# Second convolution in equal portions, layer 2's second pass over three steps, and new places for limits, gate, stores and loads

## The chip, the cores and the metric

The kernel runs on one core of one Trainium2 chip. The metric is the time of one execution on the device, in microseconds; of several runs the median is taken.

## What is computed

Sixteen images of 16 channels by 256 by 256 in fp32 go through four layers, each of the form x = x + f(gn(x)), where gn is a group norm over pairs of channels of one image (eight groups).

```python
# layer 0: a circular 3x3 convolution of gn(x)
x = x + conv3x3_circular(gn(x), L0_weight)
# layer 1: every channel alone
n = gn(x)
f = mish(conv2d(n as 1-channel images, W1, b1))          # 4 features
top, bot = f[:, :, :128], f[:, :, 128:]
ker = conv2d(relu(conv2d(bot, Wred, bred)), Wspan, bspan) # 9 taps
ti  = (patches3x3(top) * ker).sum(taps)
out = mish(conv2d(concat(ti, roll(bot, -1, channels)), W2, b2))   # 64 -> 16, "second convolution"
gate = sigmoid(conv1d(mean(out), Weca))
x = x + n * gate
# layer 2: a 16x16 channel mix, leaky relu, scaled by its own min and max
y = leaky(einsum(gn(x), roll(w)) + b)
x = x + (y - min(y)) / (max(y) - min(y) + 1e-8)
# layer 3: gates per row from dot products with the other half's sums
u, v = split(gn(x), 2 halves of channels)
x = x + concat(step(u . sum(v)) * u, step(v . sum(u)) * v)
```

## The kernel before

All engines walk through the same order of phases, each with its own instruction list, tied by semaphores (`phases`): `middle(None, 0)`, then for every image i `features(i-1, i, i+1)` and `middle(i, i+1)`, then `late(15)`. In the bodies t is the image that finishes (layers 2 and 3), i the one in layer 1 and n the one that starts (layer 0).

An image lies in `xt` as 32 blocks of 8 rows (128 partitions: 8 rows by 16 channels); two images fit. The normalised layer-1 input goes out to a scratch tensor `normalised` (SP, L298) and comes back as shifted rows `rt` (POOL, `load_r`, L336, 16 DMAs a step).

`features` has 11 steps and a twelfth (d = 11) for what is left over. Step d takes two windows of rows. On TensorE a step is: `spans_conv1(i, d, 0)` (conv1 of this step for the bottom half, interleaved with the span matmuls, part 0, of step d-1), `second(.., 0)`, `spans_conv1(i, d, 1)` (conv1 for the top half, spans part 1), `second(.., 1)`, `reduce`, `second(.., 2)`. ScalarE evicts conv1 with Mish (`bottom`, `top`) and the reduce (`reduced`). VectorE multiplies the span sums (`inverted`, part 0 at L816, part 1 at L819); spans part 1 need the first product done, since both use PSUM banks 4 to 7. The result `ti` goes by SP into the ring `near_t` (16 slots, L268), the bottom half `fb` by POOL into the ring `near_b` (18 slots, L348). `inverted` of the next step waits until near_t's loads have landed. A slot is free again when the unit of the second convolution that reads it is done.

The second convolution (`conv2`) has 16 units of 6 taps, 96 passes of 8 matmuls each. Unit u sums in PSUM bank 2 + u % 2; ScalarE takes it out with Mish (`output`, L675). `pass_table` says which passes `second(t, i, d, part)` does. Before, the table counts per step and part:

```text
step      2      3      4      5      6      7      8      9      10     11     in middle
passes    0,3,3  0,3,3  4,4,4  0,3,3  4,4,4  0,3,3  4,4,4  0,3,3  4,4,4  0,3,3  12
```

Layer 2 is done on 16 pairs of blocks, twice (`layer2`, L598): a first pass for the extremes (`z_extremes`, L870 and L871) and a second pass (`again`) whose result ScalarE scales (`y_evicted`, L710) and VectorE makes leaky and adds (`y_added_up`: L900, L903, L906). POOL sums the pairs for layer 3 (`add_up`, L355). `limits` brings the extremes over the partitions (transpose L561, DVE L875 to L892, matmul L563). After the second pass come the statistics of layer 3 (`y_moments`, `groups_y`, `y_groups`), the sum of the other half (`swap`, `y_sums`), the dot products (`y_dots`, L933), the gates (`y_gates`) and the output (`out_half`: VectorE L947, ScalarE L716), which SP stores (`store_out`, 33 DMAs of 128 KB, `OUT_STEPS`). The next image's 32 loads are `load_x` (`X_STEPS`, L258); they wait for all stores. VectorE takes the moments of the new image in the step after (`x_moments`, L823).

`middle(t, n)` does layer 0 of image n in four groups (`layer0`, 192 matmuls each, evicted by `l0_evicted`, L691), the rest of conv2, the gate of layer 1 (`tail_pool`, `tail_logit`, `tail_gate`), the update of `xt` (L753), `tail_weights`, the first pass of layer 2, and for image n the normalised input (L760).

Of the kernel before, what the change touches and what calls it, by code (L numbers as in the profile page):

```python
# [9 lines left out]
BLOCKS = SIDE // BLOCK  # L10
# [19 lines left out]
OUT_STEPS = {4: range(0, 11), 5: range(11, 22), 6: range(22, 33)}  # L30
X_STEPS = {7: range(0, 6), 8: range(6, 11), 9: range(11, 16)}
# [19 lines left out]
def pass_table():  # L51

    table, done = {}, 0
    for d in range(STEPS + 1):
        ready = TAPS * sum(last_window(u) // 2 + 2 <= d for u in range(UNITS))
        for part in range(PARTS):
            upto = done + -(-(ready - done) // (PARTS - part)) if part or ready - done > TAPS else done
            table[d, part] = [(k // TAPS, k % TAPS) for k in range(done, upto)]
            done = upto
    rest = [(k // TAPS, k % TAPS) for k in range(done, UNITS * TAPS)]  # L60
    return table, rest

# [4 lines left out]
def build(nc, x, consts, n_scr, out):  # L67
# [7 lines left out]
    with ctx:  # L75
# [163 lines left out]
        def y_pairs(d, part):  # L239

            return range(8 * d + (0, 2, 5)[part], 8 * d + (2, 5, 8)[part]) if d < 2 else ()
# [72 lines left out]
        def _(pool):  # L314
# [74 lines left out]
        def _(pe):  # L389
# [75 lines left out]
            def conv2(i, u, k):  # L465
                bank = psum[:, 2 + u % 2, :]
                if k == 0:
# [5 lines left out]
                    need(pe, c_used, i * UNITS + u - 1)  # L473
# [43 lines left out]
            def second(t, i, d, part):  # L517
                if t is not None:
                    for k in y_pairs(d, part):
                        layer2(t, k, 1)  # L520
                    if d == 2 and part == 0:
                        pe.wait_ge(y_used, (t + 1) * PAIRS)
                    if d == 2 and part == 1:
                        groups_y(t)
                    if d == 2 and part == 2:
                        swap(t)
                    if d == 3 and part == 0:
                        pe.wait_ge(vs_made, t + 1)
                for u, k in PASSES[d, part]:
                    conv2(i, u, k)  # L530

# [9 lines left out]
            def features(t, i, n):  # L541
                for d in range(STEPS + 1):
                    spans_conv1(i, d, 0)
                    if t is not None and d == 0:
                        limits(t)
# [11 lines left out]
            def limits(t):  # L557
                layer2(t, PAIRS - 2, 0)
                layer2(t, PAIRS - 1, 0)
                pe.wait_ge(ext_ready, t + 1)  # L560
                nc.tensor.transpose(small_l[0:2, 8:8 + P], ext[:, :], ident[:, :]).then_inc(ext_turned, 1)  # L561
                pe.wait_ge(ext_wide, t + 1)
                nc.tensor.matmul(small_l[:, 0:2], ext_r[:, :], ident[0:2, 0:2], start=True, stop=True).then_inc(lim_ready, 1)  # L563
                pe.wait_ge(coef2_ready, t + 1)
# [582 lines left out]
```

## Time and profile before

| | |
|---|---|
| median of 3 runs | 5567.52 us (5562.06 to 5572.44) |
| the profiled execution | 5566.11 us, its span 5564.3 us |
| granted TensorE clock, mean | 0.901 of full speed |
| TensorE matmul busy | 4495.4 us, 81% |
| POOL / VectorE / ScalarE busy | 2531.8 / 2485.0 / 2084.6 us |
| DMA | 821.65 MB, mean 148 GB/s |

The times are those of one core. Busy time counts the engines' own work; what an engine waits for is told apart from it by the semaphores. A granted clock of 0.5 means that TensorE ran at 1.2 instead of 2.4 GHz. The kernel repeats one pattern for the 16 images, so one image is read in detail.

### The profile page before, as it was taken

How to read it: one execution, taken by the hardware profiler on the slowest of the kernel's cores; microseconds unless marked ns; L12 is line 12 of the kernel's file. 1: busy time of each engine (PE TensorE's matmuls, PEld its weight loads, DVE VectorE, ACT ScalarE, POOL GpSimd, SP SyncE). 2: the span in 40 equal slices, each digit the busy share in tenths (PEclk: the TensorE clock that was granted, in tenths of full speed). 3: DMA queues.
4: the chain of work that ended last, by engine and by line, in shares of the span. 5: the costliest groups of instructions: out<-in, count | busy, mean ns of one | idle time of the engine just before them, and what ended most of it. 6: DMA issues, size and time to landing. Idle time of an engine off the chain costs nothing. (4 is left out here: it accounts for less than half of the span.)

```text
span 5564.3 us, 174536 instructions
## 1 busy us (share of the span) xinstructions
PE 4495.4 (81%) x78352; PEld 1783.7 (32%) x78352; DVE 2485.0 (45%) x4434; ACT 2084.6 (37%) x2465; POOL 2531.8 (45%) x4107
## 2 busy tenths in 40 slices
PE   4887879788788887888879788887888878888794
PEld 1332323333233332333323233332333323333231
DVE  2246253362634537254362534626345263453725
ACT  2334244342433424344343443424334243343432
POOL 3517346173642726436164452735527255271641
PEclk8998989899898998989989898898989989899897
DMA  4635637355573645736356373554736457273561
GB/s 128 176 105 163 173 104 210 106 164 155 137 201 90 189 121 154 205 92 200 98 161 195 105 206 111 161 155 125 211 92 175 134 141 204 84 204 105 157 178 33
DMA packets 592615, 821.65 MB, mean 148 GB/s; under 512 B 146752, under 2 KB 477312, under 8 KB 591872
## 3 DMA queue, kind: packets, MB, share of 16 engines
q0 software_dynamic: 222720, 471.08, 31.0%
q1 hardware_dynamic: 369152, 339.40, 21.5%
q8 instruction: 620, 10.16, 0.8%
q14 instruction: 123, 1.01, 0.1%
HBM read 400.40 MB, written 134.78 MB: 96 GB/s over the span
## 5 line engine op out<-in xcount | busy, mean ns | idle before, releaser
L336 POOL DMA_DIRECT2D rt<-normalised x2688 | 1519.2, 574 | 310.5 <-DMA normalised<-near_t 260.9
L438 PE MATMUL psum<-ft,wab 32*32 32x512 f32 x33792 | 1618.0, 624 | 20.8 <-DVE ti L816 16.4
L411 PE MATMUL psum<-rt,w 30*32 30x512 f32 x11264 | 1029.3, 646 | 650.3 <-DVE ti L816 503.5
L485 PE MATMUL psum<-near_t,w 128*32 128x512 f32 x5760 | 1402.2, 596 | 4.0 <-issue 3.7
L485 PE MATMUL psum<-near_b,w 128*32 128x512 f32 x5664 | 1405.2, 596 | 0.0
L348 POOL DMA_DIRECT2D near_b<-fb x1056 | 579.4, 563 | 1355.6 <-PE psum L485 1221.7
L438 PEld LDWEIGHTS psum<-ft,wab 32*32 32x32 f32 x33792 | 744.4, 107 | 506.5 <-issue 347.1
L816 DVE TENSOR_TENSOR ti<-psum,qt 128x2048 f32<-128x2048 f32 (+1 forms) x176 | 385.6, 2191 | 1042.9 <-PE psum L438 939.1
L651 ACT ACTIVATE ft<-psum,bcol 128x1024 f32<-128x1024 f32 (+1 forms) x352 | 378.5, 1075 | 1160.0 <-PE psum L411 1157.9
L598 PE MATMUL psum<-xt,wls 128*128 128x512 f32 x1024 | 656.7, 759 | 112.2 <-ACT yt L710 34.5
L819 DVE TENSOR_TENSOR ti<-psum,ti 128x2048 f32<-128x2048 f32 (+1 forms) x176 | 386.3, 2195 | 688.0 <-PE psum L438 687.0
L485 PEld LDWEIGHTS psum<-near_t,w 128*32 128x32 f32 x5760 | 320.4, 109 | 879.9 <-issue 840.8
L662 ACT ACTIVATE fb<-psum,bcol 128x1024 f32<-128x1024 f32 (+1 forms) x352 | 378.3, 1075 | 582.9 <-PE psum L411 581.7
L411 PEld LDWEIGHTS psum<-rt,w 30*32 30x32 f32 x11264 | 248.8, 108 | 1025.7 <-DVE ti L816 411.5
L670 ACT ACTIVATE qt<-psum,bcol 128x2048 f32<-128x2048 f32 (+1 forms) x176 | 332.6, 1890 | 424.1 <-PE psum L423 424.1
L589 PE MATMUL psum<-xt,w0s 32*32 32x512 f32 x12192 | 448.3, 615 | 38.2 <-ACT xt L691 35.1
L355 POOL TENSOR_TENSOR acc<-acc,xt 128x512 f32<-128x512 f32 x256 | 366.7, 1432 | 230.9 <-DVE xt L906 220.8
L598 PEld LDWEIGHTS psum<-xt,wls 128*128 128x128 f32 x1024 | 202.3, 228 | 525.4 <-issue 343.0
L675 ACT ACTIVATE psum<-psum,bcol 128x512 f32<-128x512 f32 x256 | 169.5, 662 | 530.3 <-PE psum L485 444.0
L988 DVE BATCH_NORM_STATS2 bn<-xt 128x6 f32<-128x512 f32 x256 | 158.1, 681 | 442.4 <-ACT xt L691 442.4
L485 PEld LDWEIGHTS psum<-near_b,w 128*32 128x32 f32 x5664 | 302.4, 108 | 4.7 <-issue 2.6
L375 POOL TENSOR_TENSOR gexp<-euler,glog 128x1 f32<-128x1 f32 x16 | 8.8, 550 | 632.6 <-DVE glog L847 632.6
(122 smaller groups left out, 3955.0 us busy)
## 6 DMA issues: line engine op xcount, KB each, us to landing
rt<-normalised POOLq DMA_DIRECT2D x2688, 120.7 KB
near_b<-fb POOLq DMA_DIRECT2D x1056, 128.0 KB
near_t<-ti SPq DMA_DIRECT2D x1040, 128.0 KB
xt<-x_dram SPq DMA_DIRECT2D x512, 128.0 KB
normalised<-near_t SPq DMA_DIRECT2D x496, 129.0 KB, 2.8
out_dram<-xt SPq DMA_DIRECT2D x496, 128.0 KB, 4.5
out_dram<-xt SPq DMA_DIRECT2D x16, 112.0 KB, 4.7
normalised<-near_t SPq DMA_DIRECT2D x16, 96.8 KB, 2.4
```

What stands on the lines that cost most here:

```text
L336: pool.dma_start(rt[32 * g:32 * g + 30, 2 * (t % 2) + s % 2, half, 0:GROUPS * PAD - 2], bass.AP(src.tensor, src.offset, [[ROW_N, 10], [1, ...
L348: pool.dma_start(near_b[:, at, 1:SIDE + 1], fb[t % 2][slot::4, :, s % 2, :]).then_inc(nb_loaded[t % 2], 16)
L355: nc.gpsimd.tensor_tensor(acc[:, :].rearrange("p (b w) -> p b w", w=SIDE), acc[:, :].rearrange("p (b w) -> p b w", w=SIDE), blocks(t, 2 * ...
L411: done = nc.tensor.matmul(psum[32 * g:32 * g + 32, a, 0:SIDE * n], w1[row:row + 30, kind, :], rt[row:row + 30, 2 * (t % 2):2 * (t % 2) + n ...
L438: done = nc.tensor.matmul(psum[32 * c:32 * c + 32, 4 + g, 0:SIDE * n], wab[32 * g:32 * g + 32, int(n == 1), part, dx, :], ft[t % 2][32 * g ...
L485: last = nc.tensor.matmul(bank[rows:rows + 32, :], w2[:, kind, tap, :], ring[:, at:at + 2, dx:dx + SIDE], start=(k == 0), stop=(k == TAPS ...
L589: last = nc.tensor.matmul(dst, weight, xt[row:row + 32, at:at + 2, dx:dx + SIDE], start=begin, stop=end)
L598: nc.tensor.matmul(psum[:, 2 + k % 2, :], wls[:, :], blocks(t, 2 * k, 2), start=True, stop=True).then_inc((z_summed, y_summed)[again], 1)
L651: nc.scalar.activation(ft[t % 2][:, 2 * turn:2 * turn + 2, 0:n, 1:SIDE + 1], psum[:, 0:2, 0:SIDE * n].rearrange("p a (s w) -> p a s w", w= ...
L662: nc.scalar.activation(fb[t % 2][:, 2 * turn:2 * turn + 2, 0:n, :], psum[:, 0:2, 0:SIDE * n].rearrange("p a (s w) -> p a s w", w=SIDE), AC ...
L816: V.tensor_tensor(dst, src, qt[:, :, 0:n, :], ALU.mult).then_inc(ab_mult, 1)
L819: V.tensor_tensor(dst, src, dst, ALU.add).then_inc(ti_made, 1)
```

## The change

Nothing in what is computed changes, and no instruction is added or dropped but for waits; the order changes, on all engines.

- Passes of conv2: per step and part 0,0,3 in step 2; 2,2,2 in step 3; 3,3,3 in steps 4 to 10; 4,4,0 in step 11; 16 in `middle`, all after group 0 of layer 0. Units 0 and 1 both use bank 2, later ones bank 3 - u % 2.
- Second pass of layer 2: pairs 0 to 3 in step 0 (parts 1 and 2), 4 to 9 in step 1, 10 to 15 in step 2. Pairs from 10 on use bank 3 alone. POOL's sums, 6, 7 and 3 in steps 0 to 2 before, are 3, 5, 5 and 3 in steps 0 to 3.
- Layer 3: statistics and swap in step 3 (before step 2), dots in steps 4 and 5 (before 3), output halves in step 5 (VectorE) and 6 (ScalarE; before 3 and 4).
- Stores: 17 and 16 in steps 6 and 7 (before 11 each in 4, 5, 6). Loads: 16 and 16 in steps 8 and 9 (before 12, 10, 10 in 7, 8, 9).
- POOL: the ring loads of step d-1 come after the row loads of step d+1 (before: those of step d after the row loads of step d+1).
- Limits: the last two first-pass pairs leave `limits`; the transpose stands between the two conv1 turns of step 0, the rest after the second.
- Middle: gate after group 0 and 1 of layer 0, statistics of layer 2 in group 2, first-pass pairs 0 to 3 in group 3, the other twelve after it. ScalarE updates `xt` in portions of 4, 5 and 7 pairs after groups 1, 2 and 3 (before 6 and 10 after groups 2 and 3).

```diff
-OUT_STEPS = {4: range(0, 11), 5: range(11, 22), 6: range(22, 33)}
-X_STEPS = {7: range(0, 6), 8: range(6, 11), 9: range(11, 16)}
+OUT_STEPS = {6: range(0, 17), 7: range(17, 33)}
+X_STEPS = {8: range(0, 8), 9: range(8, 16)}
+ADD_STEPS = {0: range(0, 3), 1: range(3, 8), 2: range(8, 13), 3: range(13, 16)}
+Y_STEPS = {0: (0, 0, 2, 4), 1: (4, 6, 8, 10), 2: (10, 12, 14, 16)}
...
+    upto = {(2, 2): 3, (3, 0): 5, (3, 1): 7, (3, 2): 9, (STEPS, 0): 76, (STEPS, 1): 80}
+    for d in range(4, STEPS):
+        for part in range(PARTS):
+            upto[d, part] = 9 * (d - 3) + 3 * (part + 1)
...
+def unit_bank(u):
+    return 2 if u < 2 else 3 - u % 2
+
+
+def y_bank(k):
+    return 2 + k % 2 if k < 10 else 3
...
             def features(t, i, n):
                 load_r(i, 0)
-                for d in range(STEPS):
+                for d in range(STEPS + 1):
                     if d + 1 < STEPS:
                         load_r(i, d + 1)
-                    if t is not None and d < 3:
-                        for k in (range(0, 6), range(6, 13), range(13, 16))[d]:
+                    if d > 0:
+                        near_bottom(i, d - 1)
+                    if t is not None and d in ADD_STEPS:
+                        for k in ADD_STEPS[d]:
                             add_up(t, k)
-                        if d == 2:
+                        if d == 3:
                             rstd(t, 3, tvt)
-                    near_bottom(i, d)
...
-                    if d == 2 and part == 0:
-                        pe.wait_ge(y_used, (t + 1) * PAIRS)
-                    if d == 2 and part == 1:
-                        groups_y(t)
-                    if d == 2 and part == 2:
-                        swap(t)
-                    if d == 3 and part == 0:
+                    if (d, part) == (4, 1):
                         pe.wait_ge(vs_made, t + 1)
                 for u, k in PASSES[d, part]:
                     conv2(i, u, k)
+                if t is not None:
+                    if (d, part) == (3, 0):
+                        pe.wait_ge(y_used, (t + 1) * PAIRS)
+                        groups_y(t)
+                    if (d, part) == (3, 2):
+                        swap(t)
...
-            def limits(t):
-                layer2(t, PAIRS - 2, 0)
-                layer2(t, PAIRS - 1, 0)
+            def extremes_turned(t):
                 pe.wait_ge(ext_ready, t + 1)
                 nc.tensor.transpose(small_l[0:2, 8:8 + P], ext[:, :], ident[:, :]).then_inc(ext_turned, 1)
...
+            def limits_conv1(t, i):
+                conv1_ready(i, 0, 1, 0)
+                for c in range(GROUPS):
+                    for a in range(2):
+                        conv1(i, 0, 1, 0, a, c)
+                extremes_turned(t)
+                conv1_ready(i, 0, 1, 1)
+                for c in range(GROUPS):
+                    for a in range(2):
+                        conv1(i, 0, 1, 1, a, c)
+                limits(t)
...
             def middle(t, n):
                 for g in range(4):
-                    if n is not None:
-                        layer0(n, g, 0)
-                    if t is not None and g == 3:
-                        group_stats(t, 2, small_t, mvt, (0,))
-                    if n is not None:
-                        layer0(n, g, 1)
-                    if t is not None:
-                        if g < 2:
-                            for u, k in REST[g * len(REST) // 2:(g + 1) * len(REST) // 2]:
-                                conv2(t, u, k)
-                        if g == 2:
-                            tail_logit(t)
+                    for part in range(2):
+                        if n is not None:
+                            layer0(n, g, part)
+                        if t is not None:
+                            if (g, part) == (0, 1):
+                                for u, k in REST:
+                                    conv2(t, u, k)
+                            if (g, part) == (1, 0):
+                                tail_logit(t)
+                            if (g, part) == (2, 0):
+                                group_stats(t, 2, small_t, mvt, (0,))
+                            if g == 3:
+                                layer2(t, 2 * part, 0)
+                                layer2(t, 2 * part + 1, 0)
+                if n is not None:
+                    group_stats(n, 1, small_h, mvh, (0,))
...
-                    if d == 4 and part == 0:
+                    if d == 6 and part == 0:
                         out_half(t)
...
-                        for k in ((), (), range(0, 6), range(6, PAIRS))[g]:
+                        for k in ((), range(0, 4), range(4, 9), range(9, PAIRS))[g]:
...
+                    if t is not None and g == 3:
+                        for k in range(4):
+                            z_extremes(t, k)
                     if n is not None:
                         l0_moments(n, g)
```

## Rows read from the trace of the kernel before

**Rows 1.** The head of the page: span, and busy time by engine

```profile
span 5564.3 us, 174536 instructions
...
PE 4495.4 (81%) x78352; PEld 1783.7 (32%) x78352; DVE 2485.0 (45%) x4434; ACT 2084.6 (37%) x2465; POOL 2531.8 (45%) x4107
```

**Rows 2.** Busy time by stage, image 6: length, engines (instructions), clock, DMA share, GB/s

```profile
2045.35:2087.20 41.85, 39.76 (x896) 16.49 (x892) 9.99 (x27) 12.92 (x18) 1.25 (x2) 1.00 0.01 3
2087.20:2116.25 29.05, 18.46 (x33) 5.81 (x33) 21.53 (x41) 18.76 (x20) 5.31 (x9) 0.84 0.55 154
2116.25:2133.76 17.51, 11.57 (x43) 3.41 (x43) 5.81 (x25) 3.00 (x3) 14.18 (x25) 0.60 0.80 215
2133.76:2167.39 33.63, 28.74 (x381) 10.48 (x380) 29.57 (x38) 20.90 (x22) 25.20 (x33) 0.94 0.39 102
2167.39:2196.22 28.83, 19.48 (x346) 7.98 (x345) 18.25 (x24) 7.20 (x6) 26.61 (x36) 0.82 0.57 156
2196.22:2215.94 19.72, 15.43 (x340) 6.12 (x336) 15.08 (x53) 7.20 (x7) 11.13 (x20) 1.00 0.63 173
2215.94:2240.79 24.85, 21.98 (x394) 8.51 (x390) 13.03 (x35) 15.72 (x25) 14.33 (x24) 0.93 0.57 168
2240.79:2258.58 17.79, 15.42 (x346) 6.75 (x342) 4.58 (x2) 7.21 (x7) 11.13 (x20) 1.00 0.96 251
2258.58:2279.17 20.59, 20.59 (x388) 7.60 (x384) 4.58 (x2) 7.98 (x9) 13.23 (x24) 1.00 0.88 267
2279.17:2317.56 38.39, 36.02 (x736) 14.99 (x732) 11.05 (x7) 15.18 (x16) 24.34 (x44) 1.00 0.86 227
2317.56:2347.42 29.86, 17.31 (x341) 6.58 (x337) 9.64 (x10) 7.20 (x7) 6.67 (x12) 0.77 0.59 164
2347.42:2367.58 20.16, 20.16 (x394) 8.92 (x390) 8.36 (x9) 5.42 (x9) 3.77 (x7) 1.00 0.49 161
2367.58:2379.94 12.36, 11.36 (x300) 7.85 (x296) 3.37 (x7) 1.50 (x5) 0.71 (x1) 1.00 0.14 47
```

**Rows 3.** PE timeline: start, length, what, count, idle time before and its releaser

```profile
2079.95 1.47 PE L589 MATMUL psum<-xt,w0s 32*32 32x512 f32 x33 [1.90 <-ACT xt L691]
...
2151.23 1.13 PE L598 MATMUL psum<-xt,wls 128*128 128x512 f32 x2
...
2179.94 1.02 PE L411 MATMUL psum<-rt,w 30*32 30x512 f32 x1 [8.08 <-DVE ti L816]
...
2247.63 0.61 PE L411 MATMUL psum<-rt,w 30*32 30x512 f32 x1 [2.37 <-DVE ti L816]
...
2334.58 1.05 PE L411 MATMUL psum<-rt,w 30*32 30x512 f32 x1 [12.55 <-DVE ti L816]
```

**Rows 4.** DVE timeline, step 9

```profile
2332.23 2.29 DVE L816 TENSOR_TENSOR ti<-psum,qt 128x2048 f32<-128x2048 f32 x1 [7.66 <-DMA near_t<-ti]
```

**Rows 5.** Timeline of SP, steps 8 and 9, DMA issues

```profile
2297.78 12.85 SPq L258 DMA_DIRECT2D xt<-x_dram  x12
2311.73 7.40 SPq L268 DMA_DIRECT2D near_t<-ti  x6
```

**Rows 6.** Groups of instructions by line: busy us, mean ns, idle before

```profile
L355 POOL TENSOR_TENSOR acc<-acc,xt 128x512 f32<-128x512 f32 x256 | 366.7, 1432 | 230.9 <-DVE xt L906 220.8
...
L906 DVE SCALAR_TENSOR_TENSOR xt<-yt,cst,xt 128x512 f32<-128x512 f32 x256 | 246.5, 963 | 0.6
L900 DVE SCALAR_TENSOR_TENSOR yt<-yt 128x512 f32<-128x512 f32 x256 | 224.2, 876 | 115.3 <-ACT yt L710 113.8
...
L903 DVE BATCH_NORM_STATS2 bn<-xt 128x6 f32<-128x512 f32 x256 | 174.5, 682 | 0.0
```

**Rows 7.** Timeline of POOL, step 8

```profile
2298.91 8.92 POOL L336 DMA_DIRECT2D rt<-normalised  x16
```

**Rows 8.** Timeline of ScalarE, step 4

```profile
2221.48 7.96 ACT L716 ACTIVATE xt<-xt,obi,osc 128x256 f32<-128x256 f32 x16
```

**Rows 9.** The source view of L298 (stores to the scratch), its last line

```profile
DMA to landing us min/median/max: 1.9/2.7/6.6
```

More of the change, by code:

```diff
@@ L51, in pass_table @@
 def pass_table():
+    upto = {(2, 2): 3, (3, 0): 5, (3, 1): 7, (3, 2): 9, (STEPS, 0): 76, (STEPS, 1): 80}
+    for d in range(4, STEPS):
+        for part in range(PARTS):
+            upto[d, part] = 9 * (d - 3) + 3 * (part + 1)
     table, done = {}, 0
     for d in range(STEPS + 1):
-        ready = TAPS * sum(last_window(u) // 2 + 2 <= d for u in range(UNITS))
         for part in range(PARTS):
-            upto = done + -(-(ready - done) // (PARTS - part)) if part or ready - done > TAPS else done
-            table[d, part] = [(k // TAPS, k % TAPS) for k in range(done, upto)]
-            done = upto
+            end = upto.get((d, part), done)
+            assert end <= TAPS * sum(last_window(u) // 2 + 2 + (part == 0) <= d for u in range(UNITS))
+            table[d, part] = [(k // TAPS, k % TAPS) for k in range(done, end)]
+            done = end
     rest = [(k // TAPS, k % TAPS) for k in range(done, UNITS * TAPS)]
     return table, rest
+def unit_bank(u):
+    return 2 if u < 2 else 3 - u % 2
+def y_bank(k):
+    return 2 + k % 2 if k < 10 else 3
 PASSES, REST = pass_table()
@@ L239, in y_pairs @@
         def y_pairs(d, part):
-            return range(8 * d + (0, 2, 5)[part], 8 * d + (2, 5, 8)[part]) if d < 2 else ()
+            return range(Y_STEPS[d][part], Y_STEPS[d][part + 1]) if d in Y_STEPS else ()
         block = ctx.enter_context(nc.Block())
@@ L465, in conv2 @@
             def conv2(i, u, k):
-                bank = psum[:, 2 + u % 2, :]
+                bank = psum[:, unit_bank(u), :]
                 if k == 0:
@@ L542, in features @@
                 for d in range(STEPS + 1):
-                    spans_conv1(i, d, 0)
                     if t is not None and d == 0:
-                        limits(t)
+                        limits_conv1(t, i)
+                    else:
+                        spans_conv1(i, d, 0)
                     if n is not None and d == STEPS:
@@ L596, in layer2 @@
                 else:
-                    need(pe, y_used, t * PAIRS + k - 1)
-                nc.tensor.matmul(psum[:, 2 + k % 2, :], wls[:, :], blocks(t, 2 * k, 2),
+                    need(pe, y_used, t * PAIRS + (k - 1 if k < 10 else k))
+                nc.tensor.matmul(psum[:, y_bank(k) if again else 2 + k % 2, :], wls[:, :], blocks(t, 2 * k, 2),
                                  start=True, stop=True).then_inc((z_summed, y_summed)[again], 1)
@@ L618, in middle @@
                     tail_bias(t)
-                    layer2(t, 0, 0)
-                    layer2(t, 1, 0)
-                if n is not None:
-                    group_stats(n, 1, small_h, mvh, (0,))
-                if t is not None:
-                    for k in range(2, PAIRS - 2):
+                    for k in range(4, PAIRS):
                         layer2(t, k, 0)
             def late(t):
+                extremes_turned(t)
                 limits(t)
@@ L929, in y_sums, with y_dots @@
                 dve.wait_ge(vs_made, t + 1)
-            def y_dots(t, half):
-                for at in range(HALF * half, HALF * half + HALF):
+            def y_dots(t, begin, end):
+                for at in range(begin, end):
                     last = V.scalar_tensor_tensor(out=junk[at % 8].rearrange("p (b w) -> p b w", b=1), in0=blocks(t, at, 1), scalar=gm3[:, 0:1],
@@ L1012, in middle @@
                 if t is not None:
-                    for k in range(2, PAIRS):
+                    tail_bias(t)
+                    for k in range(4, PAIRS):
                         z_extremes(t, k)
@@ L1022, in late @@
                 y_sums(t)
[L1023 to L1024 removed]
+                y_dots(t, 0, BLOCKS)
                 y_gates(t)
```

42 lines of the change are left out of this document (20 added, 22 removed).

## The prediction

> **What bounds the kernel now.** I read the page first. TensorE is the busiest engine at 81% of the span; no other passes 45% [rows 1]. So I ask where TensorE is idle, and where it runs at half clock. For that I cut one image (number 6, from its first layer-0 matmul to that of image 7, 334.6 us) into stages [rows 2]. In what follows "step d" is pass d of `features`; in rows 2 the first layer 0 is followed by the end of the middle, conv1 of step 0 with the limits, the rest of steps 0 and 1, and then steps 2 to 11, one row each (7 and 8 in one). Duration less PE busy is idle time: 58.3 us over the image. It is in few places: 10.6 before step 0, 5.9 in the limits, 4.9 in steps 0 and 1, 9.4 in step 2, 2.4 in each odd step, 12.6 in step 9. The clock is low next to the large ones: 0.60, 0.82 and 0.77. A step's second half waits each time for DVE's first product (L816) [rows 3]: 2.37 us where nothing is put between the halves, 8.08 in step 2, 12.55 in step 9.
>
> Two causes lie behind that. In step 2 DVE still has layer-2 pairs ahead of L816. In step 9 L816 itself waits 7.66 us for the near_t ring load of step 7 [rows 4], which stands on SP's queue behind 12 loads of the next image: they took 12.85 us to issue, the ring loads 7.40, and they landed 13 us after the last of them was issued [rows 5]. DMA engines are 0.85 to 0.96 busy in steps 5 to 8 and 0.59 in step 9 [rows 2].
>
> **Prices.** Steps 5 and 6 differ by six conv2 passes (6 against 12) and by 5.17 us of PE busy, so a pass is 0.86; an even step with none would be 20.59 - 12 x 0.86 = 10.2. A step with 9 passes is 10.2 + 7.8 = 18.0, and its three passes of 2.6 between the halves just cover the wait of 2.4 [rows 2, 3]. A layer-2 pair on PE is 1.0 (1.13 with its tail) [rows 3]. On DVE a second-pass pair is 0.88 + 0.68 + 0.96, less the overlap of one start with the end before it, 0.08 three times: 2.3. POOL's sum of a pair is 1.43 [rows 6]. Sixteen row loads cost POOL 8.92 [rows 7]; the out_half on ScalarE 7.96 [rows 8].
>
> **The change, stage by stage (us of one image, before -> after).**
>
> *Layer 0: 41.85 -> 49.6.* All 16 remaining passes now follow group 0 (12 before): +3.4. Groups 1 and 2 have no passes behind them, so PE waits for the eviction twice instead of once (1.90 each, I take 2.2 for one more) [rows 3]. Two layer-2 pairs stand inside group 3: +2.1.
>
> *To conv1: 29.05 -> 28.2.* The chain is evictions, moments, n_coef, normalising, stores, row loads. Two pairs less on DVE ahead of n_coef gain 2.4, but extremes 2 and 3 stand ahead of the last moments and give 1.4 back. Twelve first-pass pairs run beside this chain; their DVE part (12 x 1.3) ends some 4 us before conv1 could start, so the two pairs that were done after conv1 are now free.
>
> *Limits: 17.5 -> 7.5.* Leave: two first-pass pairs, two second-pass pairs, the wait for DVE between them. Stay: two conv1 turns at half clock, 2.0 each, one wait of 1.4, and some 2.1 for transpose, matmul and coefficients.
>
> *Rest of steps 0 to 2, up to step 3: 33.63 + 28.83 = 62.5 -> 52.5.* This is DVE-bound. The first eviction is 6.4 us in (conv1 and `top` ahead of it, 4.4, pairs and activation), then 16 x 2.3 = 36.8, then four products of 2.3: 52.4. Before, DVE was done at about 46.7 of these 62.5, and PE then had still 15.8 of its own work that now goes on meanwhile or later. Six passes move out; three stay.
>
> *Step 3: 19.7 -> 23.0.* The statistics of layer 3 now wait here: PE reaches them at 6.2 and DVE is ready at 8.5 (2.3 idle). POOL is late next: its order is row loads, ring loads of step 2 (whose last needs unit 0, done only in part 1), then the last three sums, 4.3 us; they end at about 21.9. The swap behind them ends the step.
>
> *Step 4: 24.85 -> 18.0; step 5: 17.8 -> 18.0; step 6: 20.6 -> 23.3.* The half output is no longer on ScalarE in step 4 but in step 6, where `top` stands behind it: 5.6 + 7.96 + 1.1 = 14.7, needed at 10.5, so 4.2 idle and about 1 us of slow clock. That is moved, not removed. DVE's dots are spread so that L816 is no longer late.
>
> *Steps 7 and 8: 38.4 -> 38.0; step 9: 29.86 -> 21.0; step 10: 20.2 -> 18.0; step 11: 12.4 -> 13.1.* I take 18.0 each and add 2 and 3 us for ring loads behind stores. Step 11 gains two passes and loses its 1.0 idle.
>
> *Ring loads behind row loads (POOL):* near_b of step d lands in step d+1 at about +18, and `bottom` of step d+2 needs it at 18 + 1.2. Hidden, by 1 to 2 us; without this cover each even step would pay.
>
> Sum: 49.6 + 28.2 + 7.5 + 52.5 + 23.0 + 18.0 + 18.0 + 23.3 + 38.0 + 21.0 + 18.0 + 13.1 = 310.2, against 334.6: 24.4 saved.
>
> Fourteen such images give 342. The first has no second pass beside it; I give it 17 (the step-9 wait and three of 2.4). The last loads no next image, so its step 9 has nothing to lose: 24.4 - 8.9 = 15.5. Together 374. The profiled execution took 5566.1 (span 5564.3); 5566.1 - 374 = 5192. The median of the runs is 1.4 above it: 5194, say 5195.
>
> **DMA, the cost that the trace does not show.** 33 stores now leave in steps 6 and 7 (before 4, 5, 6), 32 loads in steps 8 and 9 (before 7, 8, 9). Below: a ring load in a calm queue lands about 2.7 us after its issue, the median of the scratch stores (1.9 to 6.6) [rows 9]; the last one of an odd step is issued when the step after it ends, and is wanted 4.5 later: no wait. Above: the 13 us of rows 5. In steps 6 to 9 the demand is 65 big transfers plus four steps' own, about 22 MB in 72 us, 305 GB/s, where step 6 had 267 at 0.88 busy [rows 2]. That says some waiting. But the loads now fall where POOL has few row loads left (step 10's eight, then none), and there the loads went well: the ring loads of step 8 did not make DVE wait. I take 5 us an image, nearer the lower end, since no stage with stores made L816 wait.
>
> **Rivals.**
> 1. *The ring-load wait stays.* For: rows 4 and 5, and the higher demand. Against: steps with stores only have no such wait. Once an image (12.6 and 1.9 slow clock, less the 5 taken): 14.9 saved, 14 x 14.9 + 32 = 241, 5325. Twice: 0.4 saved, 5530, hardly a change.
> 2. *Slower: ring slots come free too late.* Units are now finished later, and the last near_t pair of odd steps is released only by the last pass of the next step, 4.5 us before L816 wants it. If it lands after 13.6 us, as with loads in the queue, four steps (5, 7, 9, 11) wait 9 us each, 36 against 24.4: 15 x 12 = 180 slower, 5745. It decides from 10.6 us on. Against: near_t after stores did not delay L816.
> 3. *The change of order does not pay in steps 0 to 2*, because DVE and POOL slow each other and the single bank of pairs 10 to 15 serialises PE and ScalarE: 62.5 -> 60. Then 17 saved: 5300.
>
> **Numbers.** Forecast 0.60, with its own range 5110 to 5310 (17 to 30 us an image; rival 3 is its upper end, 0.1 of it). Ring wait once 0.20, twice 0.05. Slots too late 0.06. Better than 5110: 0.05; the rest between. The range 5110 to 5400 leaves out the doubled wait, the slots and the very good case. Faster by over 0.2% (11 us, about what measuring this kernel can tell) 0.91, within it 0.02, slower 0.07.
>
> **What would show it.** Layer-0 to layer-0 near 310. Idle before the second half: none in steps 4, 5, 7, 8, 10; about 2 in step 3's statistics and 3 before the swap; 4 inside step 6; under 4 in steps 8 and 9. Conv1 of step 0 with no layer-2 work behind it. L816 waiting for near_t in more than one step, or for more than 5 us, makes the prediction wrong; so does a second pass longer than 53 us.

## The result, and the profile after

The changed kernel takes 5412.65 us (median of 4 runs, 5390.73 to 5414.5), the kernel before 5566.5 us (median of 4); ratio 0.9714, 95% interval [0.9687, 0.9741]. It is faster by 2.9%. Forecast were 5195 us and a range of 5110 to 5400: the sign is right, the gain is 154 us instead of 372, and the time lies outside the range.

The head of the page of the changed kernel, and of its chain of waits one line. They answer to [rows 1].

```profile
span 5412.5 us, 174539 instructions
...
PE 4516.4 (83%) x78352; PEld 1767.4 (33%) x78352; DVE 2486.0 (46%) x4434; ACT 2079.4 (38%) x2465; POOL 2536.0 (47%) x4107
...
PE 55%; DMA 13%; DVE 10%; ACT 7%; SPq 6%; POOL 4%; issue 3%; DVEq 0%; ACTq 0%; POOLq 0%
```

The work is the same and TensorE is busy for 21 us more (4516.4 against 4495.4), so what fell is idle time. DMA has 13% of the chain. The page of the kernel before follows its chain over 1% of the span only, so this share has no counterpart; the waits have one. The view of waits (engine and line that wait, whom for, us in total, times, longest) of the changed kernel:

```profile
DVE ti L846 <- DMA near_t<-ti: 798.1, 100, 14.2
...
PE psum L426 <- DVE ti L846: 198.9, 100, 6.3
...
ACT fb L692 <- DMA near_b<-fb: 58.8, 19, 4.1
```

L846 is the first product, L816 before. It waited for near_t loads 16 times and 103.8 us in the kernel before, once an image; now 100 times, six or seven an image. Not all of DVE's wait costs TensorE time. The conv1 matmuls behind it wait 198.9 us in all, where they waited 503.5 us for L816 before: TensorE's waits for the first product fell, but what is left of them is now mostly a wait for ring loads.

The stages of the same image 6 in the changed kernel (columns as in [rows 2]; here steps 7 and 8 have a row each, and steps 0 and 1 too):

```profile
1988.70:2041.05 52.35, 47.86 (x939) 20.63 (x935) 12.56 (x31) 15.03 (x21) 1.25 (x2) 0.93 0.02 5
2041.05:2070.54 29.49, 18.12 (x33) 6.04 (x33) 22.19 (x45) 16.64 (x17) 5.29 (x9) 0.84 0.56 158
2070.54:2079.20 8.66, 4.74 (x35) 1.08 (x36) 2.08 (x16) 2.23 (x2) 7.63 (x14) 0.50 0.83 221
2079.20:2091.71 12.51, 10.85 (x73) 2.62 (x73) 3.73 (x5) 5.85 (x6) 8.59 (x14) 0.62 0.55 132
2091.71:2109.40 17.69, 16.10 (x300) 6.90 (x301) 16.26 (x20) 10.70 (x12) 15.74 (x27) 1.00 0.59 159
2109.40:2137.58 28.18, 21.38 (x324) 6.85 (x324) 23.18 (x24) 12.15 (x13) 27.54 (x34) 0.94 0.56 169
2137.58:2159.55 21.97, 18.89 (x349) 7.48 (x345) 8.60 (x14) 7.09 (x7) 16.86 (x28) 0.92 0.50 153
2159.55:2177.61 18.06, 18.06 (x362) 6.73 (x361) 12.61 (x41) 7.22 (x7) 15.66 (x29) 1.00 0.91 217
2177.61:2197.59 19.98, 18.11 (x371) 7.47 (x367) 14.36 (x46) 7.98 (x9) 11.15 (x20) 1.00 0.72 166
2197.59:2220.65 23.06, 19.64 (x370) 7.50 (x366) 6.34 (x8) 14.83 (x23) 16.07 (x29) 0.93 0.81 177
2220.65:2243.96 23.31, 19.59 (x365) 7.19 (x361) 4.58 (x2) 7.98 (x9) 8.94 (x18) 0.93 0.85 229
2243.96:2264.26 20.30, 19.42 (x377) 8.31 (x373) 4.58 (x2) 7.20 (x7) 14.38 (x26) 1.00 1.05 289
2264.26:2285.12 20.86, 18.09 (x365) 6.83 (x361) 8.71 (x10) 7.98 (x9) 4.31 (x8) 1.00 0.77 218
2285.12:2302.69 17.57, 17.57 (x371) 8.07 (x367) 8.76 (x10) 4.64 (x7) 2.17 (x4) 1.00 0.64 199
2302.69:2316.51 13.82, 13.00 (x311) 6.67 (x307) 5.57 (x11) 2.39 (x7) 2.33 (x4) 1.00 0.29 94
```

Set beside the sum of the prediction:

```text
stage              before   forecast   after   after - forecast
layer 0             41.85     49.6     52.35     +2.7
to conv1            29.05     28.2     29.49     +1.3
limits              17.51      7.5      8.66     +1.2
rest of 0, 1, 2     62.46     52.5     58.38     +5.9
step 3              19.72     23.0     21.97     -1.0
step 4              24.85     18.0     18.06     +0.1
step 5              17.79     18.0     19.98     +2.0
step 6              20.59     23.3     23.06     -0.2
steps 7 and 8       38.39     38.0     43.61     +5.6
step 9              29.86     21.0     20.86     -0.1
step 10             20.16     18.0     17.57     -0.4
step 11             12.36     13.1     13.82     +0.7
sum                334.6     310.2    327.8     +17.6
```

A step with nothing late costs 18.06, as worked out. In steps 5 to 9 the first product begins late. To follow one case, note how the steps are counted: the ring loads near_t of step d are issued during TensorE's step d + 1, and the first product in TensorE's step d + 2 waits for them. Here are the near_t loads of step 4, issued in step 5, and the product that waits for them in step 6. The timelines of the changed kernel for SP, POOL, DVE and PE, one fence each:

```profile
2193.51 5.04 SPq L282 DMA_DIRECT2D near_t<-ti  x6
```

```profile
2194.70 9.56 POOL L350 DMA_DIRECT2D rt<-normalised  x16
```

```profile
2205.87 2.29 DVE L846 TENSOR_TENSOR ti<-psum,qt 128x2048 f32<-128x2048 f32 x1 [6.52 <-DMA near_t<-ti]
```

```profile
2208.22 1.06 PE L426 MATMUL psum<-rt,w 30*32 30x512 f32 x1 [3.42 <-DVE ti L846]
```

SP's six ring loads are issued up to 2198.55, POOL starts its 16 row loads 1.2 us after the first of them, and the last ring load lands just before 2205.87, 7.8 us after its issue began. That stretch has no output stores. TensorE's wait of 3.42 us is the whole idle time of step 6 in this image (23.06 less 19.64). In the kernel before, the two bursts stood apart. Two steps further on in its image 6, for example, the row loads were issued from 2280.10 to 2289.0 and SP's ring loads (near_t of step 6) from 2292.81, after them:

```profile
2280.10 8.92 POOL L336 DMA_DIRECT2D rt<-normalised  x16
```

There the last ring load landed 2.1 us after its issue. The same loads of step 6 in the changed kernel, with row loads issued from 1.2 us after the first of them, landed after 7.5 us. The busy time from the first ring load's issue to the last landing, for step 4 in the changed kernel and for step 6 in the kernel before (columns as in [rows 2]):

```profile
2193.51:2205.87 12.36, 11.29 (x219) 4.59 (x214) 5.77 (x19) 7.61 (x11) 11.70 (x20) 1.00 0.91 200
```

```profile
2292.81:2299.19 6.38, 6.38 (x138) 2.81 (x140) 0.00 (x0) 3.67 (x4) 1.86 (x4) 1.00 0.58 191
```

The DMA engines are 0.91 busy in the first and 0.58 in the second.

The trace has the landing of nearly every DMA. The medians over images 1 to 14, last issue of a step's near_t loads to its last landing, in us (worked out from the semaphore events):

```text
near_t of step      0    1    2    3    4    5    6    7     8    9
before             4.7  3.4  2.3  2.3  2.2  3.0  2.2  13.9  2.1  3.2
after              4.7  3.0  3.1  7.7  7.1  7.1  6.7  6.8   3.9  3.6
last issue, before 6.2  5.7  5.5  5.7  5.5  5.8  6.4  9.2   5.5  5.6   (after the second product began)
last issue, after  7.0  5.9  5.8  6.5  5.5  6.9  5.9  6.6   5.7  6.2
```

So the long landing of step 7's loads is gone, and five landings of about 7 us, of steps 3 to 7, have come. The last issue is about 1 us later than before in steps 0, 3 and 5, and 0.6 in step 9. Relative to the first ring load, the row loads begin about 2 us before it in steps 3, 5 and 7 and 1.2 us after it in steps 4 and 6 (medians, changed kernel). In the kernel before they begin 5.9 to 7.8 us after it in steps 1 to 7, about when the ring loads have landed. In step 4 only one near_b load is issued between the first ring load and its last landing, so near_b cannot be what slows it. Step 0 had the long landing already before, 4.7 us, and there row loads were issued up to 1.5 us after the first ring load: the trace of before held a case of what came.

### The profile page after: what moved, and what is told of

Its sections match the earlier page's. It is cut to its first block, busy times and chain, and to the rows that moved or that the text cites. A ratio compares the mean times of both kernels' runs of the same rounds, so it can differ in the third digit from the quotient of the medians.

```text
span 5412.5 us, 174539 instructions
## 1 busy us (share of the span) xinstructions
PE 4516.4 (83%) x78352; PEld 1767.4 (33%) x78352; DVE 2486.0 (46%) x4434; ACT 2079.4 (38%) x2465; POOL 2536.0 (47%) x4107
## 4 chain that ended last, share of the span: by engine, by line
PE 55%; DMA 13%; DVE 10%; ACT 7%; SPq 6%; POOL 4%; issue 3%; DVEq 0%; ACTq 0%; POOLq 0%
PE psum L500 18%; PE psum L453 13%; DMA near_t<-ti 9%; PE psum L617 8%; PE psum L426 7%; DVE ti L846 4%; PE psum L628 4%; POOL rt L350 3%; PE psum L438 3%; SPq L312 3%; ACT xt L746 2%; SPq L282 2%; DMA normalised<-near_t 2%; DMA near_b<-fb 1%; ACT xt L721 1%
## 5 line engine op out<-in xcount | busy, mean ns | idle before, releaser
L500 PE MATMUL psum<-near_t,w 128*32 128x512 f32 x5760 | 1432.8, 603 | 21.4 <-ACT psum L705 16.1
L500 PE MATMUL psum<-near_b,w 128*32 128x512 f32 x5664 | 1437.4, 604 | 1.7 <-issue 1.7
L426 PE MATMUL psum<-rt,w 30*32 30x512 f32 x11264 | 1033.3, 650 | 390.6 <-DVE ti L846 198.9
L453 PEld LDWEIGHTS psum<-ft,wab 32*32 32x32 f32 x33792 | 729.8, 106 | 570.1 <-issue 384.4
L846 DVE TENSOR_TENSOR ti<-psum,qt 128x2048 f32<-128x2048 f32 (+1 forms) x176 | 385.9, 2193 | 1085.8 <-DMA near_t<-ti 798.1
L628 PE MATMUL psum<-xt,wls 128*128 128x512 f32 x1024 | 613.7, 709 | 96.0 <-ACT yt L740 62.6
L617 PE MATMUL psum<-xt,w0s 32*32 32x512 f32 x12192 | 475.5, 655 | 74.5 <-ACT xt L721 73.0
L628 PEld LDWEIGHTS psum<-xt,wls 128*128 128x128 f32 x1024 | 185.6, 213 | 511.8 <-issue 346.8
L930 DVE SCALAR_TENSOR_TENSOR yt<-yt 128x512 f32<-128x512 f32 x256 | 244.2, 954 | 177.8 <-ACT yt L740 176.5
L500 PEld LDWEIGHTS psum<-near_b,w 128*32 128x32 f32 x5664 | 305.0, 110 | 10.1 <-issue 8.1
```

Source lines behind the costliest of these rows:

```text
L426: done = nc.tensor.matmul(psum[32 * g:32 * g + 32, a, 0:SIDE * n], w1[row:row + 30, kind, :], rt[row:row + 30, 2 * (t % 2):2 * (t % 2) + n ...
L453: done = nc.tensor.matmul(psum[32 * c:32 * c + 32, 4 + g, 0:SIDE * n], wab[32 * g:32 * g + 32, int(n == 1), part, dx, :], ft[t % 2][32 * g ...
L500: last = nc.tensor.matmul(bank[rows:rows + 32, :], w2[:, kind, tap, :], ring[:, at:at + 2, dx:dx + SIDE], start=(k == 0), stop=(k == TAPS ...
L617: last = nc.tensor.matmul(dst, weight, xt[row:row + 32, at:at + 2, dx:dx + SIDE], start=begin, stop=end)
L628: nc.tensor.matmul(psum[:, y_bank(k) if again else 2 + k % 2, :], wls[:, :], blocks(t, 2 * k, 2), start=True, stop=True).then_inc((z_summe ...
L846: V.tensor_tensor(dst, src, qt[:, :, 0:n, :], ALU.mult).then_inc(ab_mult, 1)
```

## The experiments

Two theories. **A, contention:** POOL's new order puts the row loads into the time of SP's ring loads, which then land late. **B, slots:** the even distribution finishes units later, so the last ring loads are issued late. Each run stands against the kernel before on the same chip (ratio with 95% interval). That kernel's own median was 5567.08 us beside e1 to e4, 5580.36 beside e5 to e7 and 5572.33 beside e8 to e10, so kernels of different groups are compared by their ratios. The table gives for each kernel the mean time from the reduce of one step to that of the next (over images 1 to 14, from the trace), and the mean from layer 0 to layer 0.

```text
                 layer 0  reduce   reduce to reduce, steps 0-1 ... 9-10                    10 to
                 ends     of 0                                                            layer 0  image
before            42.3    99.1   20.6 29.0 20.8 24.1 19.6 19.8 19.3 20.5 30.4 19.8   16.5   339.5
after             51.7    97.8   18.0 22.6 26.3 18.4 22.8 23.9 21.4 20.2 21.0 18.1   17.4   328.0
e1 rows wait      50.4    97.0   17.9 23.2 26.2 18.3 18.1 26.2 18.0 20.5 21.2 28.9   16.5   332.1
e2 18 slots       51.2    97.9   18.0 22.2 26.9 18.3 21.7 24.6 21.5 19.7 20.4 18.2   16.8   326.2
e3 before, order  42.5    99.3   20.5 29.2 23.8 25.1 20.3 24.2 21.4 24.6 22.0 19.7   16.5   346.6
e4 old order      50.9    97.5   17.9 23.4 26.3 28.7 22.5 34.5 18.0 29.2 23.2 24.8   16.7   362.8
e5 e2 and wait    51.4    98.3   17.9 22.8 26.6 18.3 18.0 25.3 20.6 20.0 20.7 18.0   17.1   323.6
e6 output split   51.6    98.5   18.0 23.4 25.8 18.3 22.6 20.0 23.3 20.3 20.9 18.2   17.0   326.1
e7 old middle     46.2    93.1   17.9 22.5 26.3 18.3 22.8 23.8 22.2 20.6 20.6 18.1   16.9   322.9
e8 e6 and e7      46.5    93.7   18.0 22.9 25.8 18.2 22.9 20.4 22.7 20.8 20.2 18.1   17.1   321.0
e9 e8 and e5      45.8    92.8   17.9 23.3 27.1 18.3 18.0 18.9 21.4 22.3 19.6 18.1   16.8   314.5
e10 wait for 8    45.9    92.8   17.9 23.4 27.2 18.3 18.0 19.4 19.1 31.7 19.4 18.4   17.2   322.7
```

**e1: row loads wait for the ring loads.** From step 6 on.

```diff
             def load_r(i, d):
                 t = i * STEPS + d
                 need(pool, f_summed, 4 * (t - 1))
+                if d >= 6:
+                    pool.wait_ge(nt_loaded[(t - 3) % 2], LANDED[0][t - 3])
```

> The changed kernel with one wait more on POOL: from step 6 on, the row loads of a step begin only when the near_t ring loads issued three steps before have landed. Theory A (contention: ring loads and row loads now start together, so ring loads of steps 3 to 7 land 7.1 us after the last issue instead of 2.2 to 3.0): landing goes back to 2 to 4 us, L846's waits for near_t fall from 798 us in all to under 350, and some 5 us an image are saved: 5335 us, if the row loads still come in time. Theory B (slots: the last ring loads are released too late by the second convolution): the landing time after issue is not the point, the new wait only delays rows: 5412 or more.

5447.52 us, ratio 0.9777 [0.9743, 0.9811]: no gain, somewhat slower than the changed kernel. The waits:

```profile
POOL rt L352 <- DMA near_t<-ti: 637.1, 70, 14.8
...
DVE ti L848 <- DMA near_t<-ti: 342.8, 53, 13.9
...
ACT fb L694 <- DMA near_b<-fb: 256.3, 71, 6.6
```

The mechanism came out as A says: near_t of steps 3, 4 and 5 lands after 2.1, 4.1 and 2.1 us, L848's wait falls to less than half, and the time from the reduce of step 4 to that of 5 is 18.1 instead of 22.8. The total did not: near_b is issued behind the held-back rows, so ScalarE waits for it (256.3 us), and the rows slide into the stores, so that SP gets its ring loads of step 8 out 8.8 us after the product instead of 2.3 and they land after 7.2; the time from 9 to 10 is 28.9. The long landings went where the new wait acts, and the gain I expected from it (5335 us) did not come: theory A had the mechanism and not the price.

**e2: 18 slots.** near_t gets two slots more (the zeros for the borders now lie in `vs`, to make room).

```diff
-RING_T, RING_B = 16, 18
+RING_T, RING_B = 18, 18
-        n_stage = near_t[:, :, :].rearrange("p (a b) w -> p a b w", a=N_SLOTS)
+        n_stage = near_t[:, 0:16, :].rearrange("p (a b) w -> p a b w", a=N_SLOTS)
-        zero = sb("zero", [P, 129])
+        zero = vs[:, 0:129]
```

> The changed kernel with 18 instead of 16 slots in near_t, so that its last loads never wait for the second convolution. Theory B: L846's waits fall to nearly nothing, about 9 us an image saved, 5270 us. Theory A: last issues of odd steps come 1 us earlier (5.5 instead of 6.5 us after the product), landing stays near 7 us; 1 us in each of 3 or 4 steps, 5370 us, between 5360 and 5412.

5378.0 us, ratio 0.9662 [0.9625, 0.9698]. The last issue of odd steps is back at 5.5 us, landing stays at 6.4 to 7.6, and the wait is still there:

```profile
DVE ti L846 <- DMA near_t<-ti: 704.4, 94, 13.6
```

The late issues of B exist, and removing them is worth little: 34 us between the medians, 1.8 us in the mean image, and the intervals of the two ratios overlap. B's 5270 us did not come; A's number (5360 to 5412) holds.

**e3: the order alone, in the kernel before.** Only POOL's loop in `features` is changed, as in the change; the sums stay in their old steps.

```diff
-                for d in range(STEPS):
+                for d in range(STEPS + 1):
                     if d + 1 < STEPS:
                         load_r(i, d + 1)
+                    if d > 0:
+                        near_bottom(i, d - 1)
...
-                    near_bottom(i, d)
```

> The kernel before with one part of the change alone: POOL issues the near_b loads of a step behind the row loads of two steps later. Theory A: the row loads move into the time of the near_t loads, whose landing rises from 2.2 to some 7 us in steps 3 to 6; the step's first product is late by about 2 us in four or five steps, so slower than before by 5 to 8 us an image: 5650. Theory B: no slot comes later, so no change, 5566.

5698.68 us, ratio 1.0238 [1.0204, 1.0272]: this part alone costs 2.4%. Landing of near_t rises to 8.5, 8.3, 6.7, 8.0, 7.9, 7.8 and 7.8 us in steps 1 to 7, where no slot comes later than before. The view of waits has L817 (L816 before) at

```profile
DVE ti L817 <- DMA near_t<-ti: 840.9, 81, 14.7
```

against 103.8 us. The old long landing of step 7's loads, 13.9 us, falls to 7.8 here too, and step 9 shortens from 30.4 to 22.0: the row loads no longer stand beside the x loads in full. So the order is the cause of both, the gain in step 9 and the loss in the others. TensorE's waits for the product are in all no longer than before (414.9 us for L817 against 503.5). In steps 4, 6 and 8 it is the second convolution that waits, 2.7 to 3.2 us a step: 29 of these 37 waits end 0.2 us after a landing of near_t, 8 end with near_b.

**e4: the changed kernel with the old order.**

```diff
-                for d in range(STEPS + 1):
+                for d in range(STEPS):
                     if d + 1 < STEPS:
                         load_r(i, d + 1)
-                    if d > 0:
-                        near_bottom(i, d - 1)
...
+                    near_bottom(i, d)
```

> The changed kernel with POOL's old order (near_b of step d directly behind the row loads of step d+1). Theory A: near_t lands in 2 to 4 us again in the steps where row loads run earlier or later; but near_b's last pair waits for a unit that is done in part 1 of the next step, so row loads start late, at about +14 of a step, and take 9 us: conv1 waits for rows in even steps, 5 us each. Together 5400 to 5500. Theory B: waits for near_t stay at 50 us an image, and row waits come on top: 5500 or more.

5961.77 us, ratio 1.0706 [1.0667, 1.0745], far above A's range; B had set no upper bound. L845's waits for near_t do fall, to 359.0 us (A was right there and B wrong), but the time from reduce to reduce is 28 to 34 us from step 3 to 4, 5 to 6 and 7 to 8: near_b's last pair waits for a unit that is now done in the middle of the next step, and everything else on POOL stands behind it. In steps 6 and 8 TensorE waits 7.9 and 8.8 us for the row loads, and conv1 starts 0.2 us after the last has landed; in step 3 the swap waits 8.6 us for POOL's sums. With the new distribution the new order is needed; with the old distribution it is a loss. I had this wait at 5 us a step and it is about 10.

A's short landings did not come back either: near_t of steps 2, 3 and 4 lands after 8.1, 7.8 and 5.9 us. The late row loads still run beside them (from 0.5 us before the first ring load in step 2, 4.9 before in step 3, 2.3 after in step 4). Only step 5's loads, where the last row load was issued 2.2 us before the first ring load, land after 2.6.

**e5: 18 slots, and the wait for the rows of steps 6 and 7 alone.** e2 with `if d in (6, 7)` in e1's line.

> The 18-slot kernel of e2, and the wait of e1 for the row loads of steps 6 and 7 alone, where no stores are pending. Contention theory: near_t of steps 3 and 4 lands in 2 to 4 us, the two steps around them take 18 us as in e1 instead of 21.3 and 19 to 21, about 4 us an image saved against e2: 5320 us. Rival: the row loads only move into the near_t loads of the next step or hold back near_b, for which ScalarE then waits (256 us in e1), so nothing is gained: 5378 or more.

5331.81 us, ratio 0.9569 [0.954, 0.9597]: 1% better than e2. near_t of steps 3 and 4 lands after 2.1 and 3.5 us, and the time from reduce 4 to 5 is 18.0 instead of 21.7. No stores are pending in these steps; e10 shows what the same wait does where they are.

**e6: ScalarE's output instructions spread over step 6.**

```diff
-                    if d == 6 and part == 0:
-                        out_half(t)
+                    if d == 6:
+                        out_half(t, (16, 20, 26)[part], (20, 26, 32)[part])
```

> The changed kernel with ScalarE's 16 output instructions of step 6 given out over its three parts (4, 6, 6) in place of all in part 0. If the delay of top behind out_half is what makes step 6 the longest of steps 4 to 8 (24.1 us from reduce to reduce, predicted 4.2 idle and 1 of slow clock), 4 to 5 us an image go: 5345 us. Rival: L846 waits for near_t in that step anyway and the time is only moved: over 5395.

5384.23 us, ratio 0.9634 [0.9591, 0.9676]. The time from reduce 5 to 6 falls from 23.9 to 20.0, as large as expected, but the next grows from 21.4 to 23.3, so half of it is given back. In that step TensorE waits 0.8 us longer for the first product and 0.9 us for `bottom`, for which it did not wait before. TensorE's idle time in step 6 of the changed kernel is in the mean 2.4 us behind `top`, which the output delays, and 1.7 us behind the first product; here the 2.4 is gone and 1.5 is left. What remains of the gain is 1.9 us in the mean image, 27 us in all (45 by the ratios), instead of 67.

**e7: the middle of before.** Passes of conv2 8 and 8 after groups 0 and 1 of layer 0, the gate after group 2, pairs 0 and 1 and then 2 to 15 of the first pass after layer 0; the same on ScalarE and VectorE. On TensorE:

```diff
-                            if (g, part) == (0, 1):
-                                for u, k in REST:
-                                    conv2(t, u, k)
-                            if (g, part) == (1, 0):
-                                tail_logit(t)
...
+                        if g < 2:
+                            for u, k in REST[g * len(REST) // 2:(g + 1) * len(REST) // 2]:
+                                conv2(t, u, k)
+                        if g == 2:
+                            tail_logit(t)
...
-                    for k in range(4, PAIRS):
+                    for k in range(2, PAIRS):
                         layer2(t, k, 0)
```

> The changed kernel with the middle of before (conv2's last passes 8 and 8 after groups 0 and 1 of layer 0, gate in group 2, first-pass pairs 0, 1 before and 2 to 15 after the statistics), limits and steps as changed. If the new middle costs what the prediction missed (the second wait for layer-0 evictions with its slow clock, pairs inside group 3, a 5.0 us wait for the statistics), layer 0 ends 4 to 6 us earlier, conv1 starts at about 75 instead of 80 us of an image, 5 us an image saved: 5340 us. Rival: the extremes of 14 pairs after n_coef end too late and the limits wait for them, so no gain or a loss: 5410 to 5440.

5352.07 us, ratio 0.9584 [0.9563, 0.9605]. Layer 0 ends after 46.2 instead of 51.7 us, and 4.7 of these 5.5 are still there at the first reduce. This part of the change loses by 1.3%, more than any other part that was taken back alone; the new limits, which are kept here, do not need it. First stages of image 6 of this kernel (layer 0, to conv1, limits):

```profile
1963.27:2010.04 46.77, 44.69 (x934) 18.99 (x930) 9.99 (x27) 12.82 (x18) 1.25 (x2) 0.96 0.02 6
2010.04:2039.15 29.11, 20.39 (x37) 6.10 (x36) 24.44 (x46) 18.76 (x20) 5.30 (x9) 0.88 0.56 156
2039.15:2048.33 9.18, 2.90 (x36) 1.01 (x37) 2.62 (x20) 2.23 (x2) 8.12 (x15) 0.69 0.87 232
```

The extremes of 14 pairs fit beside the chain to conv1: the limits are 9.2 against 8.7.

**e8, e9, e10: together.** e8 is e6 and e7. e9 is e8 with e5's slots and wait. e10 is e9 with `if d in (6, 7, 8)`.

> The changed kernel with the edits of e6 (ScalarE's output in three parts) and e7 (middle of before) together. If the two costs are independent, their gains add: 1.3% and 0.8% against the changed kernel's ratio of 0.9714 give 0.950, 5300 us. If the ring loads bound all of steps 4 to 8, the gain of e6 is lost again: 0.958 as in e7.

5304.7 us, ratio 0.9511 [0.9488, 0.9535]: the gains add.

> e8 with the 18 slots and the wait for the row loads of steps 6 and 7 (e5). Contention theory: near_t of steps 3 and 4 lands in 2 to 4 us, 1.4% less than e8: ratio 0.937, 5225 us. If the faster steps only push the row loads into the stores: as e8.

5205.18 us, ratio 0.9343 [0.9318, 0.9368]. It beats both kernels, 6.6% under the one before. Steps 4 to 8 of its image 6:

```profile
2072.03:2090.05 18.02, 18.02 (x361) 6.69 (x360) 12.56 (x39) 7.21 (x7) 11.71 (x21) 1.00 0.79 196
2090.05:2108.07 18.02, 18.02 (x365) 6.74 (x361) 14.37 (x46) 7.98 (x9) 12.55 (x22) 1.00 0.61 169
2108.07:2130.05 21.98, 19.80 (x377) 7.52 (x373) 6.41 (x8) 12.47 (x19) 16.51 (x30) 0.92 0.70 201
2130.05:2151.35 21.30, 19.59 (x365) 6.38 (x361) 4.58 (x2) 10.23 (x15) 10.68 (x21) 1.00 1.01 271
2151.35:2174.01 22.66, 19.62 (x376) 8.11 (x373) 4.58 (x2) 7.20 (x7) 14.36 (x26) 0.92 0.95 267
```

Two steps have no idle time at all; what is left over 18 stands in steps 6 to 8.

> e9 with the wait for the row loads of step 8 as well. In e1, where step 8's rows waited too, near_t of step 5 landed in 2.05 us but ScalarE's bottom then waited for near_b in the step with the output. With the output spread, step 6 should take 18 to 20 us and 2 us an image be gained: 5200 us. Rival: near_b, issued behind the rows, is late for bottom of step 7, and the rows run into the stores: 5 us an image slower than e9, 5300 us.

5298.26 us, ratio 0.9507 [0.9476, 0.9538]. The rival holds. near_t of step 5 lands after 2.5 us and the time from 6 to 7 is 19.1, but the rows then run with the stores, SP gets its next ring loads out 7 us after the product, and they land after 11.1: the time from 7 to 8 is 31.7.

## Why the prediction was wrong

**What bounds the kernel, and the waits of before: right.** The wait in step 2 and the one behind x loads in step 9 went; step 9 came out at 20.9 against 21.0. A step of nine passes is 18.06 where nothing is late. Step 6 came out at 23.1 against 23.3. The sum had 4.2 us of idle time there behind the output; in image 6 the idle time is 3.42 and stands behind the ring loads of step 4. The two waits hide each other: in ten of the 14 images they come to 4.4 to 4.6 us together, whatever the share of each (2.4 and 1.7 in the mean), and with the output spread (e6) the step falls from 23.9 to 20.0. So the term of the output was right, and it is luck that the late ring loads, for which the sum had nothing here, add so little to it. Step 9 too has its 21.0 for another reason than given: the ring loads of step 7 still land late (6.8 us), beside row loads.

**The step that failed: "near_b of step d lands in step d+1 ... Hidden, by 1 to 2 us", and "a ring load in a calm queue lands about 2.7 us after its issue".** I costed the new order of POOL by when near_b lands, and put at nothing what it does to the landing of near_t. I did not ask what the row loads, 16 DMAs issued in 9 us, would now stand beside. Before, they were held back by near_b's slots and ran between two rounds of ring loads; now they start 2 us before SP's ring loads, when conv1 lets them, or 1.2 us after the first of them, behind the last near_b load, by turns. In steps 3 to 7 there is no calm queue any more: near_t lands after 6.7 to 7.7 us instead of 2.2 to 3.0 (13.9 in step 7). The idle time that the sum had for this, 5 us an image in steps 7 to 9, is 10.3 in the mean, in steps 5 to 9. e3 shows it with this one edit (+132 us), e1 and e5 show it by taking the overlap away. The prediction had named L816 waiting for near_t in more than one step as a sign that it is wrong, and that is what came. The estimate of 5 us of DMA waits an image was looked for in the stores; the first image, which has neither stores nor a second pass, took 313.4 us from layer 0 to layer 0, before 307.3, where I had put a gain of 17. (It took 306.2 in e1 but also 305.0 in e2, so in this one image the late slots may have a share.)

Even near_b's own lateness was not hidden everywhere. In step 2 ScalarE's first eviction waits for near_b of step 0, behind which TensorE waits 3.24 us. ScalarE and PE timelines of the changed kernel:

```profile
2114.78 1.11 ACT L692 ACTIVATE fb<-psum,bcol 128x1024 f32<-128x1024 f32 x1 [4.14 <-DMA near_b<-fb]
```

```profile
2116.04 1.03 PE L453 MATMUL psum<-ft,wab 32*32 32x512 f32 x1 [3.24 <-ACT fb L692]
```

**Steps 0 to 2, 52.5 forecast, 58.4 measured.** The sum took this stretch as bound by DVE without a break. There are breaks: the clock is 0.62 in the rest of step 0, then comes the 3.24 above, and in step 2 TensorE waits three times, 3.6 us in all, for ScalarE to empty the one bank of pairs 10 to 15 (in the same stretch before, 1.9 us in two waits). DVE's L930 also takes 954 ns where L900 took 876. Rival 3 named this stage with 60 and is nearer than my sum; the single bank was one of its reasons and is there. No run puts the two banks back or moves the pairs, so how much of the 5.9 us each of these costs is not shown.

**Layer 0, 49.6 forecast, 52.35 measured.** Both waits for evictions are 2.2, but the clock in this stretch is 0.93 instead of 1.00: some of TensorE's work ran slow, and the sum had no term for that. TensorE's busy time rose by 8.1 us where the passes and pairs moved in were priced at 5.5. e7 shows that the new middle costs more than it gives.

**The rivals.** Rival 1 was the right place (ring loads) and the wrong companion: not loads in step 8 or 9, but rows in steps 3 to 7, smaller and five times. Rival 2's mechanism exists and e2 puts it at 34 us, not clear of the noise; its price of 9 us a step did not come. The rule of the Trainium skill, page "DMA: Bandwidth & Descriptors", section "Queues, rings and completion order", that an engine takes its queues in turn, pointed the right way: SP's ring loads lose while POOL's rows are pending, 6.7 to 7.7 us to the landing against 2.2 to 3.0. Where by it I priced a second wait of TensorE of over 12 us, the changed kernel has waits of 1.5 to 3.1 us in each of steps 5 to 9 (means). Whether turns between packets or plain sharing of bandwidth make the 7 us is not told apart here; the DMA engines were 0.91 busy in the case shown, which fits both.

**Scale.** Image 6 took 334.6 us before, the mean was 339.5; after, 327.8 and 328.0. Forecast for an image were 24.4 saved, measured in the mean 11.5: 14 x 12.9 = 181 of the 222 us between the two gains; the first image is 23, the last makes up the rest: from its layer 0 to the end it takes 469.2 us, before 465.0, where I had a gain of 15.5. The failed step is not all of the miss. From step 4 to step 10 the sum has 136.3 us, image 6 took 143.1 and the mean of the times from the reduce of step 3 to that of step 10 is 145.8. That is 7 to 10 of the 18 us by which an image missed its 310.2; most of the rest stands in layer 0 and steps 0 to 2. The time is 13 us above the stated range, so without either part it would have been inside.

**Where the gain is.** Against before, by the table: step 9's wait 9.4, steps 1 to 2 and 0 to 1 together 9.0, steps 3 to 4 5.7; given back are 5.5 in steps 2 to 3 (statistics and swap moved there), and 3.2, 4.1 and 2.1 in the steps 4 to 7, where the waits of 2.4 in odd steps, now covered by passes, were exchanged for waits for ring loads, and where the output now stands (step 6).

## What to carry to other kernels

When DMAs are moved on one queue, list what every other queue issues in the new place, and price the transfer that is waited for in that company, not in a calm queue; the landing times of the trace, by step, show it at once. A wait that looks like waste (POOL behind ring slots) can be what keeps two bursts apart. Holding back the less urgent burst pays only as long as it does not fall into the next one: the same line gained 1% in two steps and cost 1.8% in the third.

## What was not expected of the hardware

Ring loads of 6 x 128 KB on SP's queue land 2.1 to 3.0 us after the last issue when no row loads are issued on POOL's queue beside them (medians of steps 2 to 6 and 8 before). Beside 16 row loads of 121 KB they land after 6.7 to 8.5 us (changed kernel and e3), with the DMA engines 0.91 busy in the case shown. Beside rows and 12 loads from x it was 13.9, and beside held-back rows and stores 11.1 (e10). Stores without row loads in the same stretch did not lengthen it by much (2.2 to 3.0 in steps 3 to 6 before), nor did near_b's six loads.
